# Cross-attention of the last two layers: distance in units between scores, transposition and output product

### What does this kernel compute?

```python
def _attention(xq, xkv, wq, wk, wv, wo, bo):
    q = (xq @ wq).reshape(B, S, N_HEADS, D_HEAD)
    k = (xkv @ wk).reshape(B, T, N_HEADS, D_HEAD)
    v = (xkv @ wv).reshape(B, T, N_HEADS, D_HEAD)
    attn = jnp.einsum('bihd,bjhd->bhij', q, k) * D_HEAD ** (-0.5)
    attn = jax.nn.softmax(attn, axis=-1)
    out = jnp.einsum('bhij,bjhd->bihd', attn, v).reshape(B, S, D_ATTN)
    return out @ wo + bo

x = _attention(h, h, sa_wq, sa_wk, sa_wv, sa_wo, sa_bo) + x        # self-attention
h = _layernorm(x, ln2_g, ln2_b)
x = _attention(h, cond_emb, ca_wq, ca_wk, ca_wv, ca_wo, ca_bo) + x # cross-attention
h = _layernorm(x, ln3_g, ln3_b)
p = h @ ff_w1 + ff_b1
a, gate = (p[..., :D_FF], p[..., D_FF:])
x = a * jax.nn.gelu(gate, approximate=False) @ ff_w2 + ff_b2 + x
```

### Which lines change?

In `cross_step` the transposition of a unit is put into the list two units behind its scores instead of three, and its output product three units behind instead of four. The loop over the steps is one step shorter. All instructions and their numbers stay; the order on PE and ACT changes.

```diff
@@ -250,10 +250,10 @@
             put("S", layer, k)
         if 0 <= k - 1 < UNITS:
             put("SM", layer, k - 1)
+        if 0 <= k - 2 < UNITS:
+            put("PT", layer, k - 2)
         if 0 <= k - 3 < UNITS:
-            put("PT", layer, k - 3)
-        if 0 <= k - 4 < UNITS:
-            put("CO", layer, k - 4)
+            put("CO", layer, k - 3)
 
@@ -296,7 +296,7 @@
             self_step(layer, s, beside)
-        for k in range(UNITS + 4):
+        for k in range(UNITS + 3):
             if k == UNITS:
                 put("F", layer, 0, 0)
             cross_step(layer, k)
```

### What did one profiled run look like?

How to read it: one execution, slowest core, us unless ns; L and a number is a source line. 1 busy time by engine, 2 the same in 40 slices (tenths; PEclk the granted TensorE clock), 3 DMA queues, 4 the chain that set the end, 5 groups by cost and what they waited for, 6 DMA issues and landing times.

```text
span 1170.3 us, 13960 instructions
## 1 busy us (share of the span) xinstructions
PE 978.9 (84%) x5520; PEld 584.2 (50%) x5520; DVE 635.7 (54%) x1059; ACT 494.1 (42%) x754; POOL 344.1 (29%) x205
## 2 busy tenths in 40 slices
PE   3889898687777848999989977778999999998777
PEld 1455455333433524555544547655455554446764
DVE  6555541442233256666665557753666675564763
ACT  3145544455356414444444433322444444443341
POOL 5000000000000024555545443300555554454320
PEclk9578998779969969999999998997999999999999
DMA  4000000000002200000000004000000000000000
GB/s 156 1 1 1 1 2 1 2 2 1 1 2 91 74 27 1 1 1 1 1 1 1 1 1 135 1 1 1 1 1 1 1 1 1 1 1 1 1 1 18
DMA packets 11163, 15.59 MB, mean 13 GB/s; under 512 B 843, under 2 KB 9132, under 8 KB 10844
## 3 DMA queue, kind: packets, MB, share of 16 engines
q1 hardware_dynamic: 11100, 14.71, 4.0%
HBM read 13.99 MB, written 0.52 MB: 12 GB/s over the span
## 4 chain that ended last, share of the span: by engine, by line
PE 67%; DVE 21%; ACT 8%; issue 3%; DMA 1%; DVEq 0%; ACTq 0%
PE st L957 10%; PE oacc L971 10%; PE work L916 5%; PE work L760 4%; PE work L933 4%; PE st L854 3%; PE oacc L874 3%; DVE mneg L1562 3%; PE work L825 3%; DVE mneg L1438 3%; PE work L923 3%; PE oacc L990 3%; PE work L1072 2%; PE oacc L1060 2%; PE work L1082 2%
## 5 line engine op out<-in xcount | busy, mean ns | idle before, releaser
L1562 DVE TENSOR_REDUCE mneg<-work 128x2 f32<-128x1024 f32 x128 | 155.9, 1222 | 96.6 <-PE work L933 96.4
L1254 ACT ACTIVATE probs<-st 128x1024 f32<-128x1024 f32 x128 | 131.1, 1024 | 102.6 <-PE st L957 102.6
L684 POOL TENSOR_TENSOR psum<-psum,probs 128x1024 f32<-128x1024 f32 x64 | 151.2, 2362 | 68.0 <-ACT probs L1254 64.9
L971 PE MATMUL oacc<-probs,v 128*64 128x512 f32 x512 | 138.7, 620 | 0.0
L684 POOL TENSOR_TENSOR psum<-probs 128x1024 f32<-128x1024 f32 x32 | 75.9, 2373 | 197.3 <-ACT probs L1254 197.3
L1231 ACT ACTIVATE prob<-st 77x512 f32<-77x512 f32 (+4 forms) x192 | 85.6, 488 | 76.9 <-PE st L858 57.7
L665 POOL MEMSET mrow<- 128x1024 f32 x1 | 1.0, 956 | 371.8 <-PE work L776 371.8
L1438 DVE TENSOR_REDUCE mneg<-work 128x2 f32<-128x256 f32 (+2 forms) x96 | 75.3, 813 | 54.6 <-PE work L828 39.2
L1558 DVE TENSOR_TENSOR lo<-work,hi 128x1024 fp32r<-128x1024 f32 x32 | 39.2, 1225 | 81.0 <-ACT hi L1281 80.9
L933 PE MATMUL work<-hi 64*128 64x512 f32 x256 | 65.7, 509 | 8.0 <-DVE lo L1558 4.6
L916 PE MATMUL work<-hT,wa 128*128 128x512 f32 x128 | 65.8, 638 | 2.3 <-ACT hT L1244 1.1
(11 more groups left out here) (182 smaller groups left out, 1936.3 us busy)
## 6 DMA issues: line engine op xcount, KB each, us to landing
wts<-wts_in SPq DMA_DIRECT2D x2, 1152.0 KB, 9.4
rows<-rows_in SPq DMA_DIRECT2D x1, 896.0 KB
w_l2m<-wts_in SPq DMA_DIRECT2D x1, 768.0 KB, 10.1
w_l3m<-wts_in SPq DMA_DIRECT2D x1, 768.0 KB, 4.2
wts<-wts_in SPq DMA_DIRECT2D x1, 640.0 KB, 5.9
x_res<-x_in SPq DMA_DIRECT2D x1, 512.0 KB, 4.1
wa<-l2saq SPq DMA_DIRECT2D x1, 512.0 KB, 3.9
wa<-l2sak SPq DMA_DIRECT2D x1, 512.0 KB, 4.7
```

Of the source, the lines that this page charges most:

```text
L684: pool.tensor_tensor(total, one, probs2[:, u], ALU.add).then_inc(pair_added, 1)
L971: mm = pe.matmul(oacc[h * HB:(h + 1) * HB, 0, :], v2[:, s % 2, u, h * HB:(h + 1) * HB], probs2[:, u, h, :], start=(u == 0), stop=(u == QT ...
L1254: act.activation(probs2[:, u], st[:, :, :], ACT.Exp, scale=HB ** -0.5).then_inc(st2_taken, 1)
L1562: dve.tensor_reduce(mneg[:, u, 0:HB + 1:HB], w[:, :, :], AX.X, ALU.max, negate=True).then_inc(work_free[it.slot], 1)
```

### How fast was the old version?

| | before |
|---|---|
| median of 3 runs (lowest to highest) | 1172.19 us (1165.24 to 1174.78) |
| profiled execution: its own time | 1172.15 us |
| profiled execution: span | 1170.3 us |
| PE busy over the span | 978.9 us (84%) |
| DVE busy | 635.7 us (54%) |
| ACT busy | 494.1 us (42%) |
| POOL busy | 344.1 us (29%) |
| 691 to 768 us (cross-attention of layer 2): PE, DVE, ACT, POOL busy | 57.59, 55.18, 27.72, 26.83 us of 77 |
| 1065 to 1143 us (cross-attention of layer 3): PE, DVE, ACT, POOL busy | 58.35, 55.79, 27.61, 26.81 us of 78 |

### What happened to the run time?

Slower: a run takes 0.89% more time than it did.

| | before | after |
|---|---|---|
| median, 9 runs each (lowest to highest) | 1172.48 us (1165.24 to 1176.78) | 1181.62 us (1178.68 to 1187.7) |
| ratio to before, 95% interval | | 1.0089 (1.0066 to 1.0111) |
| profiled execution: its own time, span | 1172.15, 1170.3 us | 1186.2, 1184.4 us |
| PE, DVE, ACT, POOL busy | 978.9, 635.7, 494.1, 344.1 us | 984.2, 635.0, 494.6, 343.8 us |

The kernel became 0.9% slower, 9.1 us in the medians. The profiled execution of after lies 4.6 us above its median, so its rows show somewhat more than the typical loss.

The account below looks back on a forecast made before the run. The prediction took a loop of waits through PE, DVE and ACT over two units to bound cross-attention, with no engine bound by busy time. It summed 1172.2 + 10.8 (waits) + 2 (layer ends) = 1185 us, between 1175 and 1194 us.

Parts of the forecast that it names:

- A loop over two units: In cross-attention, waits through PE, DVE and ACT set 5.86 us per pair; the multiplication, ending 0.90 us after the copy, would enter.
- Twelve such waits: In both cross-attention layers together, the transpositions' 12 waits would each grow by 0.90 us, 10.8 us in all.
- The end of each layer: Last transpositions ahead of the second gate product: PE idle about 0.6 us, product 0.7 us later, some 1 us per layer.
- a possible extra: Longer idle stretches of PE might cost clock and add some time; no size was given.
- The drained step: One step of draining is saved at a layer's end, but its PE work has only moved forward.
- The other side: PE and DVE absorb the later multiplication in idle time; shorter drain saves about 2 us per layer, giving 1168 us.
- the likeliest class of the forecast: Whole kernel slower by over 1%, chance 0.56; within 1% had 0.40, faster by over 1% had 0.04.

### Why was the prediction right in direction and place, and where its sizes were off?

The main cause of the loss, 9.1 us or 0.9% in the medians, is the wait of the transpositions for POOL's multiplication. With the transposition two units behind the scores, PE asks for a tile whose sum on DVE can only follow the subtraction of the next unit; POOL's 1.22 us come behind that sum, and PE's next scores stand in order behind it. With the multiplication still executed but its result unused and nobody waiting for it, the changed kernel took 1167.23 us instead of 1181.62 us; the same edit in the kernel before changed nothing that the runs resolve (1172.44 against 1172.19 us). So the loss is a wait, not work: DVE was busy for 635.0 us after and 635.7 us before, POOL for 343.8 and 344.1 us. PE's 5520 matmuls were busy for 984.2 us after and 978.9 us before, with a mean granted clock of 0.912 and 0.915 in the two profiled executions.

PE's clock does not explain the loss. Executions of one kernel differ by it: the kernel before took from 1165.19 us at a mean granted clock of 0.921 to 1177.64 us at 0.909. At the same mean clock the loss remains: at 0.918 the kernel before took 1170.42 to 1173.48 us, the changed kernel 1181.46 and 1181.62 us; at 0.920 they took 1166.23 to 1170.00 us and 1179.70 and 1179.75 us.

Point by point:

- **A loop over two units bounds cross-attention, and the multiplication would enter it.** This held. A pair of units, from the start of one multiplication on POOL to that of the unit two later, went from 5.86 to 6.70 us. The forecast was 0.90 us more for each pair, the difference between the end of the copy of the transposed tile on ACT and the end of the multiplication; 0.84 us was measured. The transpositions followed the copy by 0.14 us and follow POOL by 0.04 us in the chain of waits, which alone would make it 0.80 us.
- **Twelve such waits, each worth 0.90 us, 10.8 us.** This was the mis-sized term. From the multiplication of unit 0 to that of unit 14 the two layers together took 7.6 us more in the profiled executions. By the starts of the multiplications, 2.1 us of it came by unit 3, while the loop filled, and 5.5 us in three steps of each layer (between units 5 and 6, 7 and 8, 9 and 10), six in all. The 2.1 us need not be the wait: the changed order without it also spent 1.7 us more there in layer 2. A wait that the transpositions had before did not always lie on the path: at the last layer norm that DVE does beside the units, PE waited 4.05 us for the copy before and 3.98 us for POOL after (layer 3), and from unit 11 to unit 14 POOL's starts shifted by nothing more. Twelve waits were counted where six were paid.
- **The end of each layer, some 1 us.** This was too small: in the profiled executions the stretch from the multiplication of unit 14 to the end of the MLP's gate for the first half of the rows grew by 3.69 us in layer 2 and 3.88 us in layer 3. PE waited 2.13 us (layer 3) for the last multiplication, where about 0.6 us was forecast. What was not in the sum, only named as a possible extra, is clock: the first gate product took 3.67 us in layer 3 at a granted clock of 0.51, against 1.98 us at 1.00 before. Putting the second gate product back ahead of the last transposition cut the wait to 0.23 us in layer 2 and 0.41 us in layer 3. In layer 2, with the first gate product still at 3.78 us, the end then took 19.12 us instead of 20.84 us; in layer 3, with the first gate product at 1.98 us, it took 16.94 us, against 16.85 us before. By these single executions some 1.7 us of the growth is the place of the second gate product and some 2.2 us the clock of the first. The medians moved by 1.3 us, which is inside the uncertainty; at mean granted clocks of 0.917 and 0.918 that kernel took 1177.90 to 1180.15 us and the changed kernel 1181.46 to 1183.64 us.
- **The drained step only moves forward.** Layer 2 of the changed order without the wait bears this out: from POOL's first multiplication to that of unit 3 it took 15.54 us at a granted clock of 0.89, against 13.84 us at 0.88 before, and the end took 15.14 us against 17.15 us. What the end gains, about 2 us, the start nearly pays. Layer 3 goes the same way (16.38 against 13.52 us, and 15.23 against 16.85 us), but its start ran at 0.79 against 0.87, so clock is mixed in there.
- **The other side, 1168 us if the later multiplication were absorbed.** It wasn't absorbed. The changed order without the wait did take 1167.23 us, 5 us under the kernel before, but not for the reason given, a shorter drain: at the same mean granted clock the two agree (at 0.918, 1171.12 and 1171.18 us against 1170.42 to 1173.48 us; at 0.920, 1169.12 us twice against 1166.23 to 1170.00 us). The 5 us go with a higher granted clock, 0.9215 against 0.917 in the medians; why it was higher stays open.

That the sum, 1185 us, came out 3.4 us from the measured 1181.62 us is in part luck, since the term of the waits was too large and that of the ends too small. The kernel was 0.9% slower, and the likeliest class of the forecast was slower by over 1%. Loops and ends of the profiled executions add up to 15.2 us, more than the 9.1 us of the medians; the two profiled executions are 14.1 us apart, and that of the changed kernel is 4.6 us above its median. With the output products put ahead of the transpositions in the changed kernel the wait is hidden behind PE's own work: the pair fell to 5.84 us and the kernel to 1175.2 us, 6.4 us under the changed kernel and still 0.3% over the kernel before.

### What carries over to other kernels?

In this kernel a late hand-over between engines, and not the number of buffers, decided how near two stages of the software pipeline can stand: without the wait for POOL the nearer order lost nothing. Before bringing a consumer one step nearer, find in the timeline when its producer ends, against what ends the consumer's wait today, and whether the producer itself follows work of the next step. On an engine that executes in order, put work that is ready sooner (here the products) ahead of a consumer whose producer is late. Count only those waits as paid that lie on the chain; the ones beside DVE's layer norms added nothing here, though they were as long as 5.25 us.

### What did the runs show of the hardware?

PE's granted clock fell over its long wait at the last layer norm (0.96 in before and 0.90 in after over the 7.6 and 8.2 us that end with the wait, 0.54 and 0.50 in the work behind it) and came back at different points, though the waits were of nearly the same length. The stretches of layer 3 in before (the columns are the stretch, its length, busy us and instructions of PE, PEld, DVE, ACT and POOL, then the granted clock, DMA share and GB/s): PE's first work after a wait of 4.05 us, then the layer norm's transpositions, then the first gate product:

```profile
1127.59:1130.60 3.01, 3.01 (x16) 3.01 (x17) 1.81 (x4) 1.31 (x2) 1.79 (x2) 0.54 0.00 0
1130.60:1132.07 1.47, 0.60 (x7) 0.36 (x5) 0.00 (x0) 0.82 (x2) 0.17 (x1) 1.00 0.00 0
1132.07:1133.88 1.81, 1.81 (x4) 0.81 (x5) 0.00 (x0) 1.24 (x1) 0.00 (x0) 1.00 0.00 0
```

and in after, behind a wait of 3.98 us, with the next transpositions as a fourth:

```profile
1140.19:1143.45 3.26, 3.26 (x16) 3.26 (x17) 1.05 (x3) 1.42 (x2) 1.22 (x1) 0.50 0.00 0
1143.45:1145.38 1.93, 1.06 (x6) 0.66 (x5) 0.00 (x0) 0.82 (x2) 0.00 (x0) 0.50 0.00 0
1145.38:1148.88 3.50, 3.50 (x4) 1.39 (x5) 0.00 (x0) 1.24 (x1) 0.00 (x0) 0.51 0.00 0
1148.88:1152.85 3.97, 1.83 (x17) 1.64 (x15) 1.66 (x3) 1.28 (x2) 1.21 (x1) 1.00 0.00 0
```

At the lower level (0.50 is 1.2 GHz) the first gate product cost 1.7 us more (3.67 against 1.98 us). Which of the two happens is not settled by the order of the work alone: with the second gate product moved, the first one took 3.78 us in layer 2 and 1.98 us in layer 3, behind waits of 3.99 and 3.98 us. It does go with the change: in the profiles of the kernel before, and of both kernels without the wait for POOL, it took 1.98 us in both layers, and in the three profiles of the nearer order that keep the multiplication's result, 3.67 to 3.78 us in five of six layers. Why is not shown. The Trainium skill, page "TensorE: Matmul & The Clock Gate", section "What's actually happening", says that the lower clock is the default and that activity releases it; the trace agrees in that the clock was at its lower level behind each of these waits and rose while PE worked. Such steps, 1.7 to 1.8 us for the first gate product, are among what makes single executions of one kernel differ, so a difference of a few us in one profile has to be held against the medians, and medians against the mean granted clock.
